# Expert tiles of 128 rows, worked in pairs, in place of tiles of 256 rows

## What was changed

`TT` becomes 128. An expert's rows are padded to a multiple of 128. The table then lists 144 tiles, and a turn of the loop works two of them, `TQ` = 2, so that there are `NP` = 72 turns of again 256 rows. The two halves of a turn may belong to different experts, so each half has its own load, its own look-up of the expert, its own copy of the weights, its own matmuls of 128 columns, and its own silu, gate and bias. The copy of the turned rows, the multiplication by the routing weight and the scatter back stay as they were. The table's arithmetic handles 144 entries, with arrays of twice the steps, and the buffer of reloaded x holds 6 groups, not 7.

```diff
--- before.py
+++ after.py
@@ -36,7 +36,7 @@
 NE, NG, INTER, NSH = 16, 4, 128, 2
 NX = NE + NSH
 EPG = NE // NG
-TT = 2 * P
+TT = P
 EPS = 1e-5
 LAM_INIT = 0.8 - 0.6 * math.exp(-0.3 * (12 - 1))
 MASKED = -1e30
@@ -1906,26 +1906,30 @@
 
 
 
-    NT2 = (2 * B * S + NE * (TT - 1)) // TT
+    TQ = 2
+    NT2 = -(-((2 * B * S + NE * (TT - 1)) // TT) // TQ) * TQ
+    NP, TW = NT2 // TQ, TQ * TT
     REG = B * S + TT
     DUMP = NE * REG
     LEAST = 2 * B * S // TT
     NDUMP = NT2 - LEAST
     SPARE = DUMP - LEAST * TT
-    TQ = TT // P
     XB = 4
-    GW = E + XB
+    XI = XB * TQ
+    GW = E + XI
     RW = GW + 1
-    XN, YB, XR, NPS = 4, 6, 7, 4
+    XN, YB, XR, NPS = 4, 6, 6, 4
     DEEP, IB = 3, 8
-    EVERY = NT2 // (XR + 1)
+    EVERY = NP // (XR + 1)
     W3, W2, BE2, BI = 2 * INTER, 4 * INTER, 4 * INTER + E, 4 * INTER + 2 * E
     rows = nc.dram_tensor("moe_rows", (DUMP + NDUMP * TT, RW), F32, kind="Internal").ap()
-    outs = nc.dram_tensor("moe_outs", (2 * B * S + XB * TT, E), F32, kind="Internal").ap()
+    outs = nc.dram_tensor("moe_outs", (2 * B * S + XI * TT, E), F32, kind="Internal").ap()
     m = Placed(nc, ctx, "moe", low)
     gate_ready_c, glu_done_c, yo_read_c, c_turned_c, x_stored_c = conv
     sh = m.sb("sh", [P, G, GT, E])
-    work = m.sb("work", [P, 2 * GT * E + XN * 2 * GT * RW + 2 * EC * GN + 4 * GN])
+    FIRST = 2 * GT * E + XN * 2 * GT * RW + 2 * EC * GN + 4 * GN
+    SECOND = XB * TQ * (RW + E) + XR * GT * E + 2 * (EC + 2) * TW + 5 * 4 * INTER
+    work = m.sb("work", [P, max(FIRST, SECOND)])
 
     class Cut:
 
...
@@ -2015,15 +2020,16 @@
 
     def sync(sp):
         def tile_rows(first):
-            return rows[bass.ds(first, TT)].rearrange("(p t) e -> p (t e)", t=TQ)
+            return rows[bass.ds(first, TT)]
 
         def load_tile(i):
             if i >= XB:
                 sp.wait_ge(tx_ready, i - XB + 1)
                 sp.wait_ge(ids_ready, i - XB + 1)
                 sp.wait_ge(weights_kept, i - XB + 1)
-            first = sp.value_load(tab_i[0:1, 0, i:i + 1], min_val=0, max_val=DUMP + (NDUMP - 1) * TT)
-            sp.dma_start(xg[:, i % XB].rearrange("p t e -> p (t e)"), tile_rows(first)).then_inc(xg_loaded[i % XB], 16)
+            for t in range(TQ):
+                first = sp.value_load(tab_i[0:1, 0, i * TQ + t:i * TQ + t + 1], min_val=0, max_val=DUMP + (NDUMP - 1) * TT)
+                sp.dma_start(xg[:, i % XB, t], tile_rows(first)).then_inc(xg_loaded[i % XB], 16)
 
         def load_group(g):
             sp.dma_start(xs_of(g), at(xg_in, g)).then_inc(x_loaded[g % 2], 16)
...
@@ -2227,55 +2233,57 @@
         def tiles_and_sums():
             pe.wait_ge(tab_ready, 2)
             for n in range(2):
-                ins = nc.tensor.matmul(tp[0][0:1, n * P:n * P + NT2], tab[0:NT2, n:n + 1], C["ident"][0:NT2, 0:NT2], start=True, stop=True)
+                for j, w in enumerate((P, NT2 - P)):
+                    ins = nc.tensor.matmul(tp[0][0:1, (2 * n + j) * P:(2 * n + j) * P + w], tab[0:w, n, j:j + 1], C["ident"][0:w, 0:w], start=True, stop=True)
             ins.then_inc(tabt_ready, 1)
             pe.wait_ge(rows_ready, 5)
             pe.wait_ge(sh_ready, 2 * G)
 
             def turn(i):
-                pe.wait_ge(xg_loaded[i % XB], 16 * (i // XB + 1))
+                pe.wait_ge(xg_loaded[i % XB], 16 * TQ * (i // XB + 1))
                 if i >= 2:
                     pe.wait_ge(xgt_ready, i - 1)
                 for c in range(EC):
                     for t in range(TQ):
-                        ins = nc.tensor.transpose(tx[i % 2][:, c * TT + t * P:c * TT + (t + 1) * P], xg[:, i % XB, t, c * P:(c + 1) * P], C["ident"][:])
+                        ins = nc.tensor.transpose(tx[i % 2][:, c * TW + t * P:c * TW + (t + 1) * P], xg[:, i % XB, t, c * P:(c + 1) * P], C["ident"][:])
                 ins.then_inc(tx_ready, 1)
 
-            def expert(i):
-
-                return bass.ds(pe.value_load(tab_i[0:1, 1, i:i + 1], min_val=0, max_val=NE - 1), 1)
+            def experts_of(i):
+
+                return [bass.ds(pe.value_load(tab_i[0:1, 1, i * TQ + t:i * TQ + t + 1], min_val=0, max_val=NE - 1), 1) for t in range(TQ)]
 
             def inner(i):
                 pe.wait_ge(xgt_ready, i + 1)
-                pe.wait_ge(w13_ready, i + 1)
+                pe.wait_ge(w13_ready, TQ * (i + 1))
                 if i >= DEEP:
-                    pe.wait_ge(gx_done, i - DEEP + 1)
+                    pe.wait_ge(gx_done, TQ * (i - DEEP + 1))
                 for n in range(2):
-                    for c in range(EC):
-                        ins = nc.tensor.matmul(hx[i % DEEP][:, n * TT:(n + 1) * TT], wx[i % DEEP][:, n * W3 + c * P:n * W3 + (c + 1) * P], xgt[i % DEEP][:, c],
-                                               start=(c == 0), stop=(c == EC - 1))
+                    for t in range(TQ):
+                        for c in range(EC):
+                            ins = nc.tensor.matmul(hx[i % DEEP][:, n * TW + t * TT:n * TW + (t + 1) * TT], wx[i % DEEP][t][:, n * W3 + c * P:n * W3 + (c + 1) * P],
+                                                   xgt[i % DEEP][:, c, t * TT:(t + 1) * TT], start=(c == 0), stop=(c == EC - 1))
                 ins.then_inc(hx_ready, 1)
 
             def outer(i, one):
-                pe.wait_ge(gx_done, i + 1)
+                pe.wait_ge(gx_done, TQ * (i + 1))
                 if i >= DEEP:
-                    pe.wait_ge(unweighted, i - DEEP + 1)
+                    pe.wait_ge(unweighted, TQ * (i - DEEP + 1))
                 for t in range(TQ):
-                    ins = nc.tensor.matmul(yx[i % DEEP][:, t * E:(t + 1) * E], hg[i % DEEP][:, t * P:(t + 1) * P], xw[:, one, W2:W2 + E].rearrange("p x n -> p (x n)"),
+                    ins = nc.tensor.matmul(yx[i % DEEP][:, t * E:(t + 1) * E], hg[i % DEEP][:, t * P:(t + 1) * P], xw[:, one[t], W2:W2 + E].rearrange("p x n -> p (x n)"),
                                            start=True, stop=True)
                 ins.then_inc(yx_ready, 1)
 
             turn(0)
             turn(1)
             behind = []
-            for i in range(NT2):
-                if i + 2 < NT2:
+            for i in range(NP):
+                if i + 2 < NP:
                     turn(i + 2)
-                behind.append(expert(i))
+                behind.append(experts_of(i))
                 inner(i)
                 if i >= 2:
                     outer(i - 2, behind.pop(0))
-            for i in range(NT2 - 2, NT2):
+            for i in range(NP - 2, NP):
                 outer(i, behind.pop(0))
 
...
@@ -2368,30 +2376,33 @@
         def weights(i):
             if i >= DEEP:
                 act.wait_ge(hx_ready, i - DEEP + 1)
-            e = act.value_load(tab_i[0:1, 1, i:i + 1], min_val=0, max_val=NE - 1)
-            one = xw[:, bass.ds(e, 1), 0:W2].rearrange("p a n -> p (a n)")
-            act.activation(wx[i % DEEP], one, ACT.Copy).then_inc(w13_ready, 1)
+            for t in range(TQ):
+                e = act.value_load(tab_i[0:1, 1, i * TQ + t:i * TQ + t + 1], min_val=0, max_val=NE - 1)
+                one = xw[:, bass.ds(e, 1), 0:W2].rearrange("p a n -> p (a n)")
+                act.activation(wx[i % DEEP][t], one, ACT.Copy).then_inc(w13_ready, 1)
...
+                act.dma_start(rows[bass.ds(first, TT)], zero[:]).then_inc(zeros_stored, 16)
             act.wait_ge(rows_ready, 5)
             for r in range(XN):
                 act.wait_ge(scattered[r], 16 * 2 * GT * G // XN)
             for i in range(2):
                 weights(i)
                 copy_in(i)
-            for i in range(NT2):
-                if i + 2 < NT2:
+            for i in range(NP):
+                if i + 2 < NP:
                     weights(i + 2)
                     copy_in(i + 2)
-                e = act.value_load(tab_i[0:1, 1, i:i + 1], min_val=0, max_val=NE - 1)
                 act.wait_ge(hx_ready, i + 1)
                 if i >= DEEP:
-                    act.wait_ge(gx_done, i - DEEP + 1)
-                act.activation(sg[i % DEEP], hx[i % DEEP][:, 0:TT], ACT.Silu, bias=xw[:, bass.ds(e, 1), BI:BI + 1].rearrange("p x n -> p (x n)")).then_inc(sx_done, 1)
+                    act.wait_ge(gx_done, TQ * (i - DEEP + 1))
+                for t in range(TQ):
+                    e = act.value_load(tab_i[0:1, 1, i * TQ + t:i * TQ + t + 1], min_val=0, max_val=NE - 1)
+                    act.activation(sg[i % DEEP][:, t * TT:(t + 1) * TT], hx[i % DEEP][:, t * TT:(t + 1) * TT], ACT.Silu,
+                                   bias=xw[:, bass.ds(e, 1), BI:BI + 1].rearrange("p x n -> p (x n)")).then_inc(sx_done, 1)
 
             for g in range(G):
                 act.wait_ge(scale_ready, G + g + 1)
@@ -2537,39 +2548,45 @@
             v.tensor_copy(pad_i[:], base[0:1]).then_inc(rows_ready, 1)
             own.link(v.tensor_tensor(n_of[:], base[:], first_row[:], ALU.subtract))
             n_steps = B * S // TT
+            B2 = [P, 2, NE]
+            mine = bcast(tile_no[:].unsqueeze(2), B2)
```

(76 more changed lines are left out.)

## The computation

```python
weights, idx = _gate(xf, gate_w, gate_b)          # the two best experts of each token
combine = (jax.nn.one_hot(idx, E, dtype=xf.dtype) * weights[..., None]).sum(1)
h1 = jnp.einsum('td,edi->tei', xf, We1) + be1     # DIM 256, INTER 128, E 16
h3 = jnp.einsum('td,edi->tei', xf, We3) + be3
h = jax.nn.silu(h1) * h3
yo = jnp.einsum('tei,eid->ted', h, We2) + be2
y = jnp.einsum('te,ted->td', combine, yo)
z = jax.nn.silu(xf @ ws1 + bs1) * (xf @ ws3 + bs3) @ ws2 + bs2
return (y + z).reshape(shape)
```

## Where the time went without the edit

| | before |
|---|---|
| median of 3 runs | 3292.74 us (3288.71 to 3294.76) |
| the profiled execution | 3288.68 us |
| its span in the profile | 3286.9 us |
| TensorE busy | 3147.9 us (96%) |
| VectorE busy | 2664.1 us (81%) |
| ScalarE busy | 2331.7 us (71%) |
| GpSimd busy | 1772.5 us (54%) |
| granted TensorE clock, mean | 0.98 |

### One profiled run, no edit

The page is one execution under the profiler, slowest core; times in us unless marked ns, Lnnn a source line. Parts: engine busy times, 40 slices in busy tenths (PEclk is TensorE's granted clock), DMA queues, the critical chain, the costliest instruction groups (busy, mean ns, idle before and its releaser), DMA issues.

```text
span 3286.9 us, 113937 instructions
## 1 busy us (share of the span) xinstructions
PE 3147.9 (96%) x45502; PEld 2192.8 (67%) x45502; DVE 2664.1 (81%) x6020; ACT 2331.7 (71%) x5053; POOL 1772.5 (54%) x3181
## 2 busy tenths in 40 slices
PE   8999899999999999999999998999989989969988
PEld 6777466666666666666666665888878876648873
DVE  7887899999999999999999992666665668856657
ACT  5665488888888888888888886776766666635533
POOL 1350377777777777777777776111111116646762
PEclk9999799999999999999999999999999999989999
DMA  7788433333333333333333323222126225346658
GB/s 236 233 279 276 86 86 89 88 85 81 86 87 92 85 81 84 88 91 86 81 84 87 89 57 104 71 82 79 65 70 183 65 80 156 118 139 194 195 176 332
DMA packets 355896, 396.57 MB, mean 121 GB/s; under 512 B 118632, under 2 KB 267112, under 8 KB 351272
## 3 DMA queue, kind: packets, MB, share of 16 engines
q1 hardware_dynamic: 340488, 349.31, 37.0%
q0 software_dynamic: 13728, 37.83, 3.2%
q10 hardware_dynamic: 1152, 2.14, 0.2%
HBM read 230.29 MB, written 157.25 MB: 118 GB/s over the span
## 4 chain that ended last, share of the span: by engine, by line
PE 86%; DVE 6%; ACT 2%; issue 2%; POOL 1%; DMA 1%; SPq 1%; POOLq 0%; ACTq 0%; DVEq 0%
PE att_st L724 16%; PE att_pv L798 15%; PE att_ring L758 8%; PE att_ring L724 7%; PE prj_qk L572 4%; PE ffn_hp L1163 3%; PE ffn_ya L1144 3%; PE ffn_ya L1595 3%; PE ffn_hp L2255 3%; PE ffn_yo L1174 3%; PE att_ring L779 2%; PE ffn_ya L2201 2%; PE ffn_yo L1626 2%; PE ffn_tp L2179 2%; PE prj_v L553 2%
## 5 line engine op out<-in xcount | busy, mean ns | idle before, releaser
L851 ACT ACTIVATE att_p<-att_st 128x512 f32<-128x512 f32 (+3 forms) x3072 | 1306.9, 492 | 275.0 <-PE att_st L724 254.0
L939 DVE TENSOR_REDUCE att_mcol<-att_ring 128x1 f32<-128x512 f32 (+1 forms) x2048 | 1232.5, 650 | 44.7 <-PE att_ring L763 23.3
L724 PE MATMUL att_st<-att_ops_more 99*32 99x512 bf16 (+3 forms) x9216 | 694.5, 325 | 2.2 <-ACT att_p L851 1.3
L798 PE MATMUL att_pv<-att_p,att_va_more 128*32 128x512 f32 (+3 forms) x4608 | 476.1, 485 | 3.3 <-POOL att_p L925 2.6
L724 PEld LDWEIGHTS att_st<-att_ops_more 99*32 99x32 bf16 x9216 | 275.0, 96 | 196.2 <-issue 68.6
L925 POOL TENSOR_SCALAR_AFFINE_SELECT att_p<-att_p 128x512 f32<-128x512 f32 x512 | 320.4, 636 | 155.4 <-ACT att_p L851 146.0
L758 PE MATMUL att_ring<-att_ops_more 96*32 96x256 bf16 (+5 forms) x6912 | 389.1, 286 | 0.1
L724 PE MATMUL att_ring<-att_ops_more 96*32 96x512 bf16 x3072 | 322.2, 383 | 1.1 <-DMA att_va_more<-values 1.0
L763 PE MATMUL att_ring<-c_mask,c_identb 128*32 128x32 bf16 (+2 forms) x5632 | 305.5, 187 | 0.0
L758 PEld LDWEIGHTS att_ring<-att_ops_more 96*32 96x32 bf16 x6912 | 182.4, 96 | 118.5 <-issue 36.5
L724 PE MATMUL att_st<-att_ops 99*32 99x512 bf16 (+3 forms) x3072 | 235.6, 328 | 8.4 <-DMA att_ops<-att_mpart 8.4
(11 more groups left out here) (352 smaller groups left out, 7156.7 us busy)
## 6 DMA issues: line engine op xcount, KB each, us to landing
att_ops_more<-parts SPq DMA_DIRECT2D x1152, 64.0 KB, 2.9
parts<-prj_pt SPq DMA_DIRECT2D x128, 384.0 KB, 3.5
att_ops<-parts SPq DMA_DIRECT2D x384, 64.0 KB, 2.8
moe_work<-moe_rows SPq DMA_DIRECT2D x79, 261.0 KB
values<-prj_vs SPq DMA_DIRECT2D x16, 1024.0 KB, 6.5
heads<-att_ofin SPq DMA_DIRECT2D x128, 128.0 KB, 3.0
ffn_os<-heads SPq DMA_DIRECT2D x16, 1024.0 KB, 4.9
c_xw<-moe_outs SPq DMA_DIRECT2D x16, 1024.0 KB, 8.8
```

What stands on the lines that cost most here:

```text
L724: ins = nc.tensor.matmul(out[row:row + VC], stationary[:, row:row + VC], moving, start=start, stop=stop, tile_position=(0, row))
L798: ins = nc.tensor.matmul(op[row:row + VC, off:GN], va[t % SL][:, a, j, :], pr[:, g % R, b, off:GN], start=(j == 0), stop=(j == HB * (half ...
L851: act.activation(pr[:, g % R, b, off:GN], stp[(t * NST + n) % NS][:, off:GN], ACT.Exp, scale=SCALE).then_inc(exp_done, 1)
L939: ins = v.tensor_reduce(to[:, h, c, i % HB if c else i:(i % HB if c else i) + 1], of[:, 0:w], AX.X, ALU.max)
```

## Expected

VectorE, at 3.43 us a turn against TensorE's 3.06, was taken to pace the loop over the expert tiles after the change. 3292.7 + 7.6 (loop) + 2 (outside it) = 3302 us, range 3275 to 3322.

## Timing with the edit

Change in run time: +0.91%.

| | before | after |
|---|---|---|
| median of 4 runs | 3290.72 us | 3323.68 us (3321.56 to 3325.56) |
| ratio to before, 95% interval | | 1.0091 [1.0078, 1.0104] |
| span of the profiled execution | 3286.9 us | 3321.1 us |
| VectorE's first to last gate of the loop | 2951.3 to 3184.9 us | 2954.7 to 3218.1 us |
| turns, mean time from gate to gate | 79, 3.00 us | 72, 3.71 us |

The kernel became 0.9% slower, and the loop over the expert tiles holds it. From the first inner matmul to the start of the last multiplication by the routing weight it took 3188.7 - 2947.6 = 241.1 us before and 3222.2 - 2948.9 = 273.3 us after, 32.2 us more of the 34.2 by which the spans differ. What lies ahead of the loop grew by 1.3 us, what lies behind it by 0.7.

A forecast was written before the change was run, and what follows sets the result against it.

The forecast's parts named there:

- TensorE's own turn hardly grows: Loop over the expert tiles: TensorE's work per turn goes from 3.03 to 3.06 us, with 16 inner matmuls of 128 columns.
- VectorE becomes the pacer: Expert loop: VectorE's serial steps reach 3.43 us a turn, more than TensorE's 3.06, so VectorE sets the turn.
- The size of VectorE's turn: VectorE in the expert loop: 2.56 us, plus 0.2 and 0.1 for split gate and bias, plus 0.57 second look-up: 3.43.
- the 0.47 that was read as idle: VectorE in the loop before the change: steps of 2.56 us were said to leave 0.47 us idle in a turn.
- The sum for the loop: Expert loop: 72 turns at VectorE's pace take 247 us against 239.4 for 79 turns before, 7.6 us more.
- ScalarE comes near the same turn and gives nothing back: ScalarE in the expert loop: gains a weight copy, a silu and two look-ups, nears VectorE's turn; no time counted.
- Outside the loop, 2 us: Outside the expert loop: table compares and sums twice the elements, one x group reloads late; about 2 us more.
- The way to the other side, look-ups that hide behind running instructions: VectorE's second look-up hides, TensorE paces at 3.06 us, kernel near 3276 us; chance of faster by over 0.2%: 0.29.
- the expected gain: Expert loop: 72 turns instead of 79; were TensorE still the limit, 220 us, 19 less.

## Looking back

### Why the prediction was right in direction and too small

**The main cause.** VectorE, and not TensorE, paces the loop after the change, because it looks up two experts in every turn, one after the other, with no long instruction to hide them. A kernel with one look-up fewer on VectorE alone (which then uses the first half's expert for both halves) took 3295.6 us instead of 3323.7, against 3290.7 to 3292.8 before; one look-up more on VectorE alone, in the kernel before, took that from 3292.8 to 3333.9 us.

**TensorE's own turn hardly grows: right.** It was put at 3.06 us against 3.03. The chain shows 3.10 us early in the loop, and 3.09 in a kernel with one look-up each on VectorE, TensorE and ScalarE. 16 inner matmuls of 128 columns cost 1.79 us, 8 of 256 columns 1.73.

**VectorE becomes the pacer: right as a mechanism.** Its serial steps were forecast at 3.43 us a turn; they take 3.64 us in the trace, and 3.71 on average from gate to gate. In 64 of 71 turns VectorE's own look-up is the last thing to end before its gate.

**The size of VectorE's turn: this step was too small.** The split gate was put at 0.60 us and takes 0.52; the split bias at 0.82, takes 0.78; multiplication to cast 0.87, as forecast. The miss is in the last piece, from the cast to the next gate: forecast as two look-ups of 0.57, that is 1.14 us, measured 1.47. From the end of the last look-up to the start of the gate another 0.3 us pass, and the forecast had no term for them. In the kernel before this piece was hidden beside a wait for silu, as ScalarE's and VectorE's lines show:

```profile
2982.19 0.47 ACT L2394 ACTIVATE c_sw<-ffn_tp,c_xw 128x256 f32<-128x256 f32 x1 [1.25 <-PE ffn_tp L2255]
...
2982.87 0.48 DVE L2568 SCALAR_TENSOR_TENSOR c_sw<-ffn_tp,c_xw,c_sw 128x256 f32<-128x256 f32 x1 [0.88 <-ACT c_sw L2394]
```

Its look-up ended at 2982.4, silu at 2982.66, and the gate began at 2982.87. So VectorE had about 0.2 us to spare in a turn and not the 0.47 that was read as idle, and a second look-up of 0.6 overran it by more. The kernel before with a second look-up on VectorE added shows the same: by the forecast's steps its turn would be 2.56 + 0.57 = 3.13 us, and it took 3.53.

**The sum for the loop: 7.6 us forecast, 32.2 measured.** 72 turns at 3.43 were 247 us; 72 at the measured mean of 3.71 are 267. That is 20 of the missing 24.6 us, 15 by VectorE's steps (72 x 0.21) and 5 by the few long turns (72 x 0.07). The rest lies in the filling and draining of the loop, which the forecast left out: 273.3 us from the first inner matmul to the last multiplication are 6 us over 72 turns' worth of 3.71, and 241.1 us before are 2 us over 79 x 3.03.

**ScalarE comes near the same turn and gives nothing back: right, and not the pacer.** With one look-up less for the weights and for silu on ScalarE and one less on TensorE, the kernel still took 3317.1 us and the gates stayed 3.65 us apart. With one less on VectorE instead, silu was the last thing before the gate in 27 of 71 turns.

**Outside the loop, 2 us: right.** 1.3 us ahead of it and 0.7 behind it.

**The way to the other side, look-ups that hide behind running instructions: a real effect, but not at that place.** With the two look-ups moved behind VectorE's multiplication of 0.69 us, up to 0.6 to 0.7 us of them vanished from a turn and the kernel took 3301.6 us. Behind a cast of 0.16 us, where the change has them, they did not hide.

**The total.** 3302 us was forecast, 9 more than before, and 3323.7 measured, 31 to 33 more; that is 1.7 us beyond the range, which ended at 3322.

**What became of the expected gain.** 79 turns became 72, worth 7 x 3.03 = 21 us at TensorE's pace. With one look-up each on VectorE, TensorE and ScalarE 6 us of it were seen (3284.6 against 3290.5 us). With two on each, the turn of 3.71 us and not 3.03, so 0.68 more, times 72, gave it all back and 28 us besides.

### What to carry to other kernels

Count the look-ups of an engine (a value read from memory into a register, to address with) as serial work of that engine, about 0.6 us each here, although the profile books them as idle time; and do it for every engine of the loop before halving a tile that each of them must look up. Try to issue them right behind the longest instruction that the engine has. And idle time behind a look-up is not all slack: here 0.3 us of it pass between the end of the look-up and the start of the instruction that uses it. Take an engine's floor by adding its steps up to the start of the next instruction in a turn where it waits for nobody.

### What the runs showed of the hardware

- A look-up took 0.57 to 0.6 us of VectorE's sequence (load from the table 0.30, register operations 0.19, range check 0.02, and the steps between them). "DMA: Bandwidth & Descriptors" of the Trainium skill (Latency and other measured facts) puts a floor of about 600 ns under a `tensor_load`; the load alone is recorded at half of that here, 0.30 us, and only VectorE's whole look-up comes near it.
- The load of a look-up is not always 0.30 us. On VectorE it took over 0.4 us in 1 of 129 cases with two look-ups a turn, and in 33 of 69, up to 0.77 us, with one look-up a turn on VectorE and two on the others. The cause is not shown.
- From the end of VectorE's look-up to the start of the gate that used it 0.27 to 0.28 us passed where nothing else was waited for.
- TensorE made two such look-ups a turn and still ran early turns of 3.09 to 3.10 us without a gap; in 37 of 72 turns of the kernel after it then had a gap of 0.2 to 0.9 us ahead of the inner matmuls. VectorE lost nearly the full time of the second: with one added to VectorE in the kernel before, 41 us were lost over 79 turns.
- Transposes and float32 matmuls of 128 columns, each with its own load of 128x128 float32 weights, follow one another every 0.11 us (0.44 / 4 and 1.79 / 16), so that halving the columns and doubling the weight loads cost only 0.06 us a turn.
- The releaser that the profile infers for VectorE's gate was wrong in most turns of the loop: it named an inner matmul in 47 of 72, where VectorE's own look-up was the last thing to end in 64 of 71.
